# Building the sampling weights in six PE tiles of 32 rows by 64 columns, in place of 64x64 tiles in two rounds

## The chip, the cores and the metric

The kernel runs on one core of one Trainium2 chip. The metric is device time in microseconds, the median of several executions. The changed kernel and the kernel before compute the same.

## What is computed

The input is 32 images of 64 channels and 16 by 16 pixels. A normalisation comes first (each channel of an image is normalised together with the channel that resembles it least). Then come two layers of a deformable convolution, each followed by a batch normalisation, and at the end the residual is added. Of a layer this matters:

```python
off = make_offset(conv3x3(x, tm_w, tm_b), conv3x3(x, tr_w, tr_b))   # 9 taps, a (y, x) shift for each pixel
...
py = arange(H) + DY[k] + off_y ; px = arange(W) + DX[k] + off_x
y0 = floor(py); x0 = floor(px); wy = py - y0; wx = px - x0
cols = corner(y0, x0, (1-wy)*(1-wx)) + corner(y0, x0+1, (1-wy)*wx) \
     + corner(y0+1, x0, wy*(1-wx)) + corner(y0+1, x0+1, wy*wx)      # bilinear sample of every tap
return einsum('nckhw,ock->nohw', cols, w)
```

Outside the image a corner counts as zero. The gather with bilinear weights is done here as a product of matrices.

## The kernel before, in words

The 32 images are worked on as 16 pairs, in two layers, so there are 32 pair steps; `T` counts them. The 9 taps are taken in 3 blocks of 3 (`b` = 0, 1, 2), so there are 96 blocks in all. TensorE runs five kinds of work for a pair, each in a helper of its own:

- `conv(T)` (line 472): the 3x3 convolution that gives the offsets, 12 float32 matmuls in tiles of 128 rows by 32 columns.
- `places(T)` (line 481): two matmuls with 128x128 weights that spread the offsets to places of the taps. VectorE's `features` makes 32 numbers (FEATS) for each pixel, tap and half image out of them, and SyncE turns them by a DMA transpose into `feat_rows`. There the 128 partitions are four slots of 32 rows; the first three hold the three taps of a block, the fourth is zero.
- `build(T, b)` (line 496): for each of the three taps, the product of a mask (32 codes by 128 sources) and `feat_rows` (512 columns, float16) gives in PSUM, in `build_ps[:, j, :]` (one bank for each tap), a number for each source pixel and sampled pixel, from which one `Relu` makes the bilinear weight. Six matmuls of 512 columns.
- `weigh(T, b)` (line 510): the image times the convolution's weights, `z_ps`, 8 float32 matmuls of 192 columns.
- `sample(T, b)` (line 532): the sum over source pixels, weights `S` times `Z`, into `acc_ps`, 24 float32 matmuls of 256 columns.

`build`, `weigh` and `sample` all use tiles of 64 rows by 64 columns, of which four fit the array at once: row halves 0 and 1, column halves 0 and 1. A tap has only 32 rows of features. So before, a build tile reads 64 rows, two slots, and there are two masks: `masks[0]` is zero in the rows of slots 1 and 3, `masks[1]` in those of slots 0 and 2. Taps 0 and 1 both lie in row half 0, tap 2 lies in row half 1. The order of issue is tap 0 (half 0), tap 2 (half 1), tap 1 (half 0):

```python
for j in (0, 2, 1):
    rows = halves[j // 2]
    for c in range(2):
        mm = pe.matmul(build_ps[halves[c], j, :], masks[j % 2][rows, halves[c]],
                       feat_rows[rows, parity, b * 2 * HALVES:(b + 1) * 2 * HALVES, :], start=True, stop=True)
mm.then_inc(built, 1)
```

A float32 matmul shows as two MATMUL records and two LDWEIGHTS records in the trace, a float16 one as one of each. So a sample has 48 records, a weigh 16, a conv 24, a places 4, a build 6.

The order of the work is written out by hand, in `body`. For the pair step `T` TensorE's order is: build(T,1), weigh(T,1), conv(T+2), sample(T,0), build(T,2), weigh(T,2), places(T+2), sample(T,1), build(T+1,0), weigh(T+1,0), sample(T,2). The last two pairs of a layer have no conv and places. A build waits until ScalarE and VectorE have read the block before out of `build_ps`. ScalarE (line 370, taps 0 and 1) and VectorE (lines 717 and 719, tap 2) make `S` from `build_ps`; ScalarE also copies `z_ps` (line 363). VectorE adds up `acc_ps` after the third sample of a pair (lines 728 and 730).

Of the kernel before, what the change touches and what calls it, by code (L numbers as in the profile page):

```python
# [27 lines left out]
P = 128  # L28
# [17 lines left out]
BLOCK_TAPS = 3  # L46
# [3 lines left out]
FEATS = 32  # L50
# [3 lines left out]
SLOTS = 4  # L54
# [5 lines left out]
PLACE_SCALE = 32.0  # L60
# [10 lines left out]
              grid=(256 + HALF_PLACES, 256 + 3 * HALF_PLACES), iota=(256 + 3 * HALF_PLACES, 320 + 3 * HALF_PLACES))  # L71
CONST_COLS = 320 + 3 * HALF_PLACES
CODES = 16
CONST16_COLS = 2 * P + CODES


def wait(eng, sem, value):

    if isinstance(value, int) and value <= 0:
        return  # L80
    eng.wait_ge(sem, value)
# [14 lines left out]
def program(nc, x, consts, consts16, conv_w, conv_b, dcn_w, vecs, out):  # L96
# [3 lines left out]
    with ExitStack() as ctx:  # L100
        def sb(name, shape, dt=F32):
            return ctx.enter_context(nc.sbuf_tensor(name, shape, dt))

        def ps(name, shape, dt=F32):
            return ctx.enter_context(nc.psum_tensor(name, shape, dt))
# [6 lines left out]
        cst = sb("cst", [P, CONST_COLS])  # L112
        cst16 = sb("cst16", [P, CONST16_COLS], F16)
        wc = sb("wc", [P, 2, TAPS, TILE_COLS])
# [45 lines left out]
        build_ps = ps("build_ps", [P, BLOCK_TAPS, 512])  # L160
# [5 lines left out]
        fold = cst[:, CONSTS["fold"][0]:CONSTS["fold"][1]]  # L166
        combine = cst[:, CONSTS["combine"][0]:CONSTS["combine"][1]]
        grid = cst[:, CONSTS["grid"][0]:CONSTS["grid"][1]]
        masks = [cst16[:, 0:P], cst16[:, P:2 * P]]
        evens = cst16[:, 2 * P:CONST16_COLS].rearrange("p (n e) -> p n e", e=2)  # L170
        iota = cst[:, CONSTS["iota"][0]:CONSTS["iota"][1]]
        taken = feats[:, :, 0:BLOCK_TAPS, :]
        place_ps = side_ps[:, 1, 0:PLACES].rearrange("p (n h k) -> p n h k", h=HALVES, k=4 * BLOCK_TAPS)
# [1 line left out]
        halves = (slice(0, C), slice(C, P))  # L175
# [241 lines left out]
        def _(pe):  # L417
# [67 lines left out]
            def build(T, parity, b):  # L485

                if b == 0:
                    wait(pe, feats_turned, 16 * (T + 1))
                wait(pe, S_by_act, HALVES * (BLOCKS * T + b))
                wait(pe, S_by_dve, HALVES * (BLOCKS * T + b))  # L490
                pe.sem_inc(pe_gate, 1)

                for j in (0, 2, 1):
                    rows = halves[j // 2]
                    for c in range(2):
                        mm = pe.matmul(build_ps[halves[c], j, :], masks[j % 2][rows, halves[c]],  # L496
                                       feat_rows[rows, parity, b * 2 * HALVES:(b + 1) * 2 * HALVES, :], start=True, stop=True)
                mm.then_inc(built, 1)

# [37 lines left out]
            for layer in range(2):  # L537
                first = PAIRS * layer
                conv(first, 0, layer)
                places(first)  # L540
                weigh(first, 0, 0, layer)
                conv(first + 1, 1, layer)
                places(first + 1)
                build(first, 0, 0)

                def body(T, parity, index):
                    last = index == PAIRS - 1
                    has_second = index is None or index < PAIRS - 2
                    build(T, parity, 1)
                    weigh(T, parity, 1, layer)  # L550
                    if has_second:
                        conv(T + 2, parity, layer)
                    sample(T, parity, 0)
                    build(T, parity, 2)
                    weigh(T, parity, 2, layer)
                    if has_second:
                        places(T + 2)
                    sample(T, parity, 1)
                    if not last:
                        build(T + 1, 1 - parity, 0)  # L560
                        weigh(T + 1, 1 - parity, 0, layer)
                    sample(T, parity, 2)

                for_pairs(pe, first, body)
                pe.wait_ge(bn_dve, BN_OPS * layer + 1)
                pe.matmul(side_ps[:, 1, 0:2], fold, bmv[:, :], start=True, stop=True).then_inc(bn_folded, 1)
# [221 lines left out]
def shape_constants():  # L788

    import numpy as np  # L790
    part = np.arange(P)
    c = np.zeros((P, CONST_COLS), np.float32)

    def put(name, a):
        c[:, CONSTS[name][0]:CONSTS[name][1]] = a

    put("ident", np.eye(P))
    put("fold", part[:, None] % C == part[None, :] % C)
    combine = np.zeros((P, BLOCKS, 2, BLOCK_TAPS, 2, 2), np.float32)
    taps = np.arange(TAPS).reshape(BLOCKS, BLOCK_TAPS, 1)  # L800
    dy, dx = taps // 3 - 1, taps % 3 - 1
    for tile in range(P // TILE_COLS):
        for i in range(2):
            r = tile * TILE_COLS + i * OFFS
            for axis in range(2):
                combine[r + 2 * axis, :, i, :, axis, :] = dy
                combine[r + 2 * axis + 1, :, i, :, axis, :] = dx
                combine[r + 4 + axis, :, i, :, axis, :] = 1
    put("combine", PLACE_SCALE * combine.reshape(P, -1))
    grid = np.zeros((P, 2 * BLOCKS, HALVES, BLOCK_TAPS, 2, 2), np.float32)  # L810
    for h in range(HALVES):
        pixel = h * P + part
        grid[:, :, h, :, 0, :] = (pixel // W)[:, None, None, None]
        grid[:, :, h, :, 1, :] = (pixel % W)[:, None, None, None]
    grid[:, :, :, :, :, 1] -= 1
    put("grid", PLACE_SCALE * grid.reshape(P, -1))
    put("iota", np.arange(C))

    c16 = np.zeros((P, CONST16_COLS), np.float16)
    c16[:, 2 * P:] = np.repeat(2.0 * PLACE_SCALE * np.arange(8), 2)  # L820
    row, col = part // W, part % W
    m = np.zeros((FEATS, P), np.float32)
    for a in range(2):
        for n in range(4):
            m[ROW_CODES.start + 2 * n + a] = row == 2 * n + a
        for b in range(2):
            mine = (row % 2 == a) & (col % 2 == b)
            for n in range(4):
                m[COL_CODES.start + 8 * a + 2 * n + b] = 2.0 * (mine & (col == 2 * n + b)) - 2.0 * (mine & (col == 2 * (n + 4) + b))
            at = 2 * (1 - a) + 1 - b  # L830
            m[COARSE.start + at] = mine * WEIGHT_UNIT
            m[REST.start + at] = mine * WEIGHT_UNIT
    for j in range(SLOTS):
        at = j % 2 * P
        c16[j * FEATS:(j + 1) * FEATS, at:at + P] = m
    return c, c16


# [26 lines left out]
```

## Time and profile before

| | us |
|---|---|
| median of 3 runs | 491.69 (491.55 to 491.97) |
| the profiled execution, its own time | 492.47 |
| its span | 490.7 |
| PE matmul busy | 444.4 (91%) |
| DVE busy | 315.0 (64%) |
| ACT busy | 314.3 (64%) |
| granted clock of TensorE, mean | 0.942 |

The span is the time from the first to the last instruction of the profiled execution; what it lacks to the execution's own time lies around it. "Busy" of PE is the union of the modelled times of its matmuls: a matmul of the trace lasts until its results have left the array, so the next one begins before the last one has ended, and PE can look busy through a short pause. Where short pauses matter, the starts of the matmuls have to be read. The granted clock is 1.0 at 2.4 GHz and 0.5 at 1.2 GHz.

### The profile page before, as it was taken

The page shows a single profiled execution, that of the slowest core. Times are in us where ns is not written, and L with a number is a line of the kernel's source. Part 1 is how long each engine was busy: PE and PEld are TensorE (multiplying, and loading weights), DVE is VectorE, ACT ScalarE, POOL GpSimd, SP SyncE. Part 2 cuts the span into 40 slices and gives each one's busy share as a digit, 9 for nine tenths or more (in the row PEclk, how much of TensorE's full clock was granted, in tenths as well). Part 3 has the DMA queues.
Part 4 walks back from the last instruction along what each step waited for, and adds up shares of the span by engine and source line. Part 5 has one row for each costly group of instructions (what it writes and reads, how often), then busy time and mean ns, then how long its engine had stood idle before and what let it go on. Part 6 is the DMA issues. An engine that isn't in the chain of part 4 may idle for free.

```text
span 490.7 us, 18891 instructions
## 1 busy us (share of the span) xinstructions
PE 444.4 (91%) x7785; PEld 313.8 (64%) x7785; DVE 315.0 (64%) x861; ACT 314.3 (64%) x383; POOL 35.0 (7%) x73
## 2 busy tenths in 40 slices
PE   2865999999999999999965999999999999999990
PEld 1633677677666767677833677776777777777870
DVE  5545766666667666668424666667777666766536
ACT  3424666766667776666732576667776667766754
POOL 7100000000000000008000000000000000000000
PEclk9955999999999999999985799999999999999996
DMA  8102211111111111111001123311111011111105
GB/s 214 39 2 42 41 22 33 35 32 32 32 32 32 32 32 32 32 32 32 3 2 32 35 34 35 35 33 32 32 32 22 19 23 32 32 32 32 35 3 171
DMA packets 55360, 18.24 MB, mean 37 GB/s; under 512 B 50656, under 2 KB 55200, under 8 KB 55328
## 3 DMA queue, kind: packets, MB, share of 16 engines
q1 hardware_dynamic: 54912, 17.13, 17.5%
q0 software_dynamic: 416, 0.65, 0.6%
q8 instruction: 25, 0.41, 0.4%
q14 instruction: 7, 0.06, 0.0%
HBM read 3.09 MB, written 2.10 MB: 11 GB/s over the span
## 4 chain that ended last, share of the span: by engine, by line
PE 86%; DVE 6%; DMA 3%; ACT 2%; issue 2%; SPq 0%; DVEq 0%; ACTq 0%
PE acc_ps L532 53%; PE z_ps L510 12%; PE build_ps L496 8%; PE side_ps L472 8%; PE side_ps L481 4%; DMA feat_rows<-feats 2%; DMA xs<-in_x 1%; PE build_ps L431 1%; ACT raw L413 1%; PE acc_ps L441 1%; ACT S L370 0%; DVE feats L705 0%; DVE raw L586 0%; DVE S L719 0%; DVE flags L678 0%
## 5 line engine op out<-in xcount | busy, mean ns | idle before, releaser
L370 ACT ACTIVATE S<-build_ps,minus 128x1024 f32<-128x1024 f32 x192 | 203.4, 1110 | 127.9 <-PE build_ps L496 127.9
L532 PE MATMUL acc_ps<-S,Z 64*64 64x256 f32 x4608 | 276.2, 380 | 0.6 <-DVE raw L730 0.6
L532 PEld LDWEIGHTS acc_ps<-S,Z 64*64 64x64 f32 x4608 | 178.4, 133 | 65.1 <-issue 3.1
L717 DVE TENSOR_SCALAR S<-build_ps 128x512 f32<-128x512 f32 x96 | 65.9, 686 | 116.5 <-PE build_ps L496 116.5
L510 PE MATMUL z_ps<-wz,xflat 64*64 64x192 f32 x1536 | 107.6, 335 | 0.0
L510 PEld LDWEIGHTS z_ps<-wz,xflat 64*64 64x64 f32 x1536 | 73.7, 136 | 13.0 <-issue 0.3
L363 ACT ACTIVATE Z<-z_ps 128x768 f32<-128x768 f32 x96 | 77.6, 809 | 5.5 <-PE z_ps L510 5.5
L496 PE MATMUL build_ps<-feat_rows,cst 64*64 64x512 f16 x576 | 66.0, 387 | 10.6 <-DMA feat_rows<-feats 6.0
L719 DVE TENSOR_SCALAR S<-build_ps 128x512 f32<-128x512 f32 x96 | 65.4, 681 | 0.0
L472 PE MATMUL side_ps<-xpad,wc 128*32 128x256 f32 (+1 forms) x768 | 43.5, 365 | 4.8 <-ACT xpad L349 2.7
L496 PEld LDWEIGHTS build_ps<-feat_rows,cst 64*64 64x64 f16 x576 | 26.6, 108 | 27.1 <-issue 12.7
L472 PEld LDWEIGHTS side_ps<-xpad,wc 128*32 128x32 f32 x768 | 23.4, 119 | 29.0 <-issue 17.6
L299 POOL COPY xflat<-xpad 128x256 f32<-128x256 f32 x32 | 12.8, 402 | 407.7 <-PE z_ps L510 374.9
L728 DVE COPY raw<-acc_ps 128x256 f32 (+1 forms) x32 | 13.6, 424 | 22.4 <-PE acc_ps L532 22.4
L705 DVE TENSOR_TENSOR feats<-col_code,row_sign 128x288 f16<-128x288 f16 x64 | 26.3, 453 | 0.0
L481 PEld LDWEIGHTS side_ps<-cst,conv_sb 128*128 128x128 f32 x128 | 18.3, 207 | 11.1 <-issue 7.8
L481 PE MATMUL side_ps<-cst,conv_sb 128*128 128x72 f32 x128 | 23.1, 308 | 2.4 <-ACT conv_sb L358 2.4
L678 DVE TENSOR_TENSOR flags<-near,cst 128x1152 f16<-128x1152 f16 x32 | 24.1, 752 | 0.0
L358 ACT ACTIVATE conv_sb<-side_ps,bc 128x256 f32<-128x256 f32 x32 | 15.4, 481 | 7.2 <-PE side_ps L472 7.2
L724 DVE BATCH_NORM_STATS2 bstats<-raw (+1 forms) x32 | 13.7, 427 | 3.8 <-DVE raw L730 0.2
L664 DVE TENSOR_TENSOR place<-side_ps,cst 128x144 f32<-128x144 f32 x32 | 9.8, 307 | 9.4 <-PE side_ps L481 9.4
L431 PE MATMUL build_ps<-cst,raw 128*128 128x128 f32 x32 | 6.3, 339 | 9.8 <-DVE raw L586 9.8
(85 smaller groups left out, 213.3 us busy)
## 6 DMA issues: line engine op xcount, KB each, us to landing
xs<-in_x SPq DMA_DIRECT2D x4, 512.0 KB, 6.3
out<-raw SPq DMA_DIRECT2D x7, 256.0 KB, 2.5
wz<-in_dcn_w POOLq DMA_DIRECT2D x2, 288.0 KB, 5.6
feat_rows<-feats SPq DMA_TRANSPOSE x32, 3.7
out<-raw SPq DMA_DIRECT2D x2, 128.0 KB, 2.2
cst<-in_consts SPq DMA_DIRECT2D x1, 204.0 KB, 5.3
cst<-in_consts SPq DMA_DIRECT2D x1, 68.0 KB, 5.1
cst<-in_consts SPq DMA_DIRECT2D x1, 64.0 KB, 3.4
```

The costliest lines, as they stand in the source:

```text
L358: act.activation(conv_sb[:, :], side_ps[:, 0, :], ACT.Identity, bias=bc[:, layer:layer + 1]).then_inc(conv_copied, 1)
L363: act.activation(Z[:, (parity + b) % 2, :, :, :].rearrange("p i h c -> p i (h c)"), z_ps[:, :, 0:HALVES * BLOCK_COLS], ACT.Copy).then_inc( ...
L370: act.activation(S[:, (parity + b) % 2, half, 0:ACT_TAPS, :], build_ps[:, 0:ACT_TAPS, :], ACT.Relu, bias=minus2[:, :], scale=1.0 if half = ...
L472: mm = pe.matmul(side_ps[32 * g:32 * g + 32, 0, rows.start * W:rows.stop * W], wc[:, layer, k, :], xpad[parity][:, rows.start + dy:rows.st ...
L481: mm = pe.matmul(place_ps[:, :, h, :], conv_sb[:, h * P:(h + 1) * P], combine, start=True, stop=True)
L496: mm = pe.matmul(build_ps[halves[c], j, :], masks[j % 2][rows, halves[c]], feat_rows[rows, parity, b * 2 * HALVES:(b + 1) * 2 * HALVES, :] ...
L510: mm = pe.matmul(z_ps[halves[c], i, h * BLOCK_COLS:(h + 1) * BLOCK_COLS], xflat[parity][halves[i], pixels], wz[halves[i], layer, h, b * BL ...
L532: mm = pe.matmul(acc_ps[halves[i], g, 0:HW], Z[halves[g], slot, i, half, j * C:(j + 1) * C], S[halves[g], slot, half, j, i * HW:(i + 1) * ...
L678: ins = dve.tensor_tensor(flags[:, :, :, :].rearrange("p t a (n e) -> p (t a) n e", e=2), near[:, :, :, :].rearrange(by_axis).unsqueeze(2) ...
L705: ins = dve.tensor_tensor(taken[:, :, :, at:at + 8], col_code[:, :, :].rearrange(by_slot, j=BLOCK_TAPS), row_sign[:, :, a:a + 1].rearrange ...
L717: dve.tensor_scalar(S[:, slot, 0, ACT_TAPS, :], build_ps[:, ACT_TAPS, :], -2.0, 0.0, ALU.add, ALU.max).then_inc(S_by_dve, 1)
L719: dve.tensor_scalar(S[:, slot, 1, ACT_TAPS, :], build_ps[:, ACT_TAPS, :], 2.0, 0.0, ALU.add, ALU.min).then_inc(S_by_dve, 1)
```

## The change

The features and the product stay as they are. The matmuls of a build are now tiles of 32 rows by 64 columns, one slot of `feat_rows` each: tap 0 in rows 0 to 31, tap 1 in rows 32 to 63, tap 2 in rows 64 to 95, each in both column halves. The second mask is gone, and the one mask has no zero rows for another tap; the constants in float16 shrink from 272 to 144 columns. The number of matmuls (six a build) and their 512 columns stay, and so does the place of every build in TensorE's order; only the order of the taps inside one is now 0, 1, 2.

```diff
-CONST16_COLS = 2 * P + CODES
+CONST16_COLS = P + CODES
...
-        masks = [cst16[:, 0:P], cst16[:, P:2 * P]]
-        evens = cst16[:, 2 * P:CONST16_COLS].rearrange("p (n e) -> p n e", e=2)
+        masks = cst16[:, 0:P]
+        evens = cst16[:, P:CONST16_COLS].rearrange("p (n e) -> p n e", e=2)
...
                 pe.sem_inc(pe_gate, 1)
-
-                for j in (0, 2, 1):
-                    rows = halves[j // 2]
+                for j in range(BLOCK_TAPS):
+                    rows = slice(j * FEATS, (j + 1) * FEATS)
                     for c in range(2):
-                        mm = pe.matmul(build_ps[halves[c], j, :], masks[j % 2][rows, halves[c]],
+                        mm = pe.matmul(build_ps[halves[c], j, :], masks[rows, halves[c]],
                                        feat_rows[rows, parity, b * 2 * HALVES:(b + 1) * 2 * HALVES, :], start=True, stop=True)
                 mm.then_inc(built, 1)
...
-    c16[:, 2 * P:] = np.repeat(2.0 * PLACE_SCALE * np.arange(8), 2)
+    c16[:, P:] = np.repeat(2.0 * PLACE_SCALE * np.arange(8), 2)
...
-    for j in range(SLOTS):
-        at = j % 2 * P
-        c16[j * FEATS:(j + 1) * FEATS, at:at + P] = m
+    for j in range(BLOCK_TAPS):
+        c16[j * FEATS:(j + 1) * FEATS, 0:P] = m
```

## Rows read from the trace of the kernel before

**Rows 1.** The page: busy time, granted clock by slices, chain by engine.
```profile
PE 444.4 (91%) x7785; PEld 313.8 (64%) x7785; DVE 315.0 (64%) x861; ACT 314.3 (64%) x383; POOL 35.0 (7%) x73
...
PEclk9955999999999999999985799999999999999996
...
PE 86%; DVE 6%; DMA 3%; ACT 2%; issue 2%; SPq 0%; DVEq 0%; ACTq 0%
```
**Rows 2.** Waits: who waited for whom, us in total, times, longest us.
```profile
PE build_ps L496 <- DMA feat_rows<-feats: 6.0, 2, 3.1
PE build_ps L496 <- ACT S L370: 4.6, 2, 2.3
...
PE acc_ps L532 <- DVE raw L730: 0.6, 1, 0.6
...
ACT S L370 <- PE build_ps L496: 127.9, 96, 5.4
```
**Rows 3.** Chain of waits, one pair step: start us, us, what.
```profile
100.36 2.75 PE acc_ps L532 x48
103.11 0.37 PE build_ps L496 x5
103.48 0.70 PE z_ps L510 x15
104.18 0.59 PE side_ps L481 x4
...
107.53 0.37 PE build_ps L496 x5
...
112.27 1.11 PE side_ps L472 x24
113.38 2.75 PE acc_ps L532 x48
```
**Rows 4.** Timeline, sample(7,0) into build and weigh: start us, us, records.
```profile
102.72 0.40 PE L532 MATMUL acc_ps<-S,Z 64*64 64x256 f32 x4
102.93 0.40 PE L496 MATMUL build_ps<-feat_rows,cst 64*64 64x512 f16 x4
...
102.93 0.60 PE L496 MATMUL build_ps<-feat_rows,cst 64*64 64x512 f16 x6
...
103.15 0.39 PE L496 MATMUL build_ps<-feat_rows,cst 64*64 64x512 f16 x2
103.16 0.53 PE L510 MATMUL z_ps<-wz,xflat 64*64 64x192 f32 x6
```
**Rows 5.** Timeline, weigh into places (64x64 to 128x128 tiles).
```profile
103.49 0.69 PE L510 MATMUL z_ps<-wz,xflat 64*64 64x192 f32 x10
...
104.11 0.33 PE L481 MATMUL side_ps<-cst,conv_sb 128*128 128x72 f32 x1
```
**Rows 6.** Timeline, conv into sample (128x32 to 64x64 tiles), first two rounds.
```profile
112.87 0.51 PE L472 MATMUL side_ps<-xpad,wc 128*32 128x256 f32 x12
...
113.31 0.45 PE L532 MATMUL acc_ps<-S,Z 64*64 64x256 f32 x4
...
113.58 0.15 PEld L532 LDWEIGHTS acc_ps<-S,Z 64*64 64x64 f32 x4
```
**Rows 7.** Timeline of the setup, 128x64 into 128x128 tiles.
```profile
15.23 0.46 PE L441 MATMUL acc_ps<-S 128*64 128x64 f32 x9
...
15.62 0.33 PE L431 MATMUL build_ps<-cst,raw 128*128 128x128 f32 x1
```
**Rows 8.** One line's instructions (510, then 532): duration ns min/median/max.
```profile
L510 PE MATMUL z_ps<-wz,xflat x1536: 322/323/580, 32.2 to 471.7; 64*64 64x192 f32 x192
...
L532 PE MATMUL acc_ps<-S,Z x4608: 375/376/687, 48.2 to 476.9; 64*64 64x256 f32 x192
```
**Rows 9.** Timeline, layer 1 opening at the lower clock.
```profile
40.65 1.06 PE L496 MATMUL build_ps<-feat_rows,cst 64*64 64x512 f16 x6 [3.09 <-DMA feat_rows<-feats]
...
44.01 1.06 PE L496 MATMUL build_ps<-feat_rows,cst 64*64 64x512 f16 x6 [2.30 <-ACT S L370]
...
44.44 1.91 PE L510 MATMUL z_ps<-wz,xflat 64*64 64x192 f32 x16
```

## The prediction

> **What bounds the kernel now.** I read the page first. PE is busy 91% of the span and the chain that ended last is PE for 86% [rows 1]; ACT and DVE stand at 64%. The waits say the same from the other side: PE waited for DMA and ACT only twice each before a build, and once for DVE before a sample, 11.2 us in all, while ACT waited for a build all 96 times [rows 2]. So nothing but TensorE's own stream sets the pace between the openings of the layers, and a saving or a cost there lands in the time one for one. The chain over one pair step shows the stream without a break: conv, sample, build, weigh, places, sample and so on, 11.91 us from the sample at 100.36 to the conv at 112.27, 13.02 us from sample to sample [rows 3]. In it a build stands with 0.37 us and a weigh with 0.70.
>
> Next I read starts, since busy time can't show a pause this short. A sample's matmul lasts 376 ns [rows 8], but its rounds of four begin 0.21 to 0.22 us apart: 102.72, then the build's first round at 102.93 [rows 4]. I use 0.216 for a slot (twelve rounds make up most of a sample's 2.75). So a record lasts 0.16 us beyond its slot. A weigh's record of 323 ns [rows 8] then has a slot of 0.163, and its four slots, one after the other on each row half, make 0.65.
>
> **What is removed.** The build's first round (four records) holds taps 0 and 2; the second, from 103.15, holds tap 1 alone, in row half 0 [rows 4]. Row half 1 isn't idle then: the weigh's first records begin at 103.16 beside it, so the half that has two taps sets the pace. From the end of the sample's slots (102.93) to the end of the weigh's (103.49 + 0.69 less 0.16, so 104.02 [rows 4, 5]) are 1.09 us, which is 2 x 0.216 + 0.65. With three row groups side by side the second round is gone: **-0.216 us a block** in TensorE's stream, if nothing comes instead.
>
> **What is added.** Before, sample, build, weigh and sample all have 64x64 tiles, and build follows sample without a pause [rows 4]. Now each build is a stretch of 32x64 tiles between 64x64 ones, so each block has two more changes of tile shape. The trace shows three kinds of such a change. Weigh to places, 64x64 to 128x128: slots end at 104.02, the next matmul starts at 104.11, 0.09 us [rows 5]. Conv to sample, 128x32 to 64x64: 112.87 + 0.51 less 0.16 is 113.22, the next start is 113.31, 0.09 us [rows 6]. In the setup, where only the columns of the tile change, 128x64 to 128x128: 15.23 + 0.46 less 0.16 is 15.53, the next start is 15.62, again 0.09 us [rows 7]. So the pause is the same whichever side of the tile changes. Behind it the first round is longer: four records last 0.45 in place of 0.40, and the next loads of weights come at 113.58, 0.27 after the first start in place of 0.216 [rows 4, 6]. That 0.05 is the load of 64 columns, which in an unbroken stream is done ahead. **A change of shape costs 0.14 us.** No row shows a change in which only the rows of the tile differ. Its price is bounded by zero (as sample to build now) and by some 0.20 (the 0.09 and a load of 128 columns, twice 0.05). I take 0.14, since all three kinds that the trace has agree on the pause and the 64 columns match.
>
> Beside these are the offsets: records of a round begin 7 ns apart (four last 0.40 where one lasts 0.376 [rows 4, 8]). A shape change waits for the last of the sample's four, 0.02, the last of six begins 0.035 after the first, and the weigh's four start together instead of following the halves, 0.01.
>
> The sum of a block: 2 x 0.14 + 0.02 + 0.035 + 0.01 - 0.216 = **+0.13 us**. In the third block of a pair step, where sample(T,2) follows the weigh, the sum is the same: row half 1 runs ahead by a round before, but that lead is lost at the next conv, and half 0 sets the pace through it.
>
> **How many blocks pay.** Each layer opens at 1.2 GHz (granted clock 0.5, slices 3 and 4 and again after the middle [rows 1]) with two builds that PE waits for, DMA before the first and ACT before the second [rows 2, 9]. Those 4 blocks stand apart; 92 x 0.13 = **+12.0 us**.
>
> At an opening the lower clock makes a round of 512 columns 0.43 us. The first build lasts 1.06 [rows 9], comes after places (a shape change that is there already, in the shadow of the 3.09 wait), and loses 0.43 less 0.02 for the offsets: 0.41 earlier for ACT, and ACT's first S is what the second build waits for. The second build loses 0.43 too and has a change behind it, before the weigh at 44.44 in that stretch. No row gives its price at this clock; it lies between the 0.14 of the full clock and twice that, and I take 0.2: 0.43 - 0.03 - 0.2 = 0.20. Two openings: **-1.2 us**. At a layer's end, the steps without a conv, PE waits 0.55 for DVE's sum before a sample [rows 2]; the longer build and weigh before it come out of that wait: **-0.2 us** over both layers.
>
> At nothing I count: the mask's smaller load (32 KB less in the setup, behind the inputs), the order of the taps, ACT and DVE. A build reports done when its last matmul ends, at 0.43 + 0.16 after the sample before and 0.02 + 0.14 + 0.035 + 0.216 + 0.16 = 0.57 now, so ACT and DVE start at about the same time and have 0.13 us more a block. Should PE's stream be longer, nobody else is nearer to being late.
>
> **Sum:** 12.0 - 1.2 - 0.2 = +10.6 on the profiled execution's 492.47, so 503.1. That execution lies 0.78 above the median of the runs shown; against 491.69 it is **502.3 us**, slower by 2.2%. What a measurement of this kernel can tell from no change is about 0.2%, 1.0 us.
>
> **The rule on the other side.** The Trainium skill, TensorEngine Tiling (Array Packing), Key Properties, has it that a change of the tiling mode drains the engine, not one of the tile alone. By that rule a 32x64 build between 64x64 work pays twice, as in my sum; the trace agrees for the shapes it holds, with 0.09 us. Its Theoretical Speedup table gives a contraction of 32 rows four tiles at once in place of two, and by that alone the sum would be that of the first rival.
>
> **The rivals.**
> *No pause where only the rows of the tile change, or one too short to matter.* For it: the columns stay 64, and conv and places, the shapes with a pause, all use 128 rows, so they need both row halves at once. Against it: the setup's change, where the 128 rows stay and only the columns change, pauses the same 0.09 [rows 7]. Then a block saves 0.216 less 0.02: 92 x -0.2 = -18.4, the openings -1.6, so 471.7: faster by 4%. It decides as soon as a change costs under (0.216 - 0.065) / 2 = 0.075 us. Chance 0.13.
> *The pause is there, but weights are loaded in its shadow*, since a set can be loaded behind the one in use: each change 0.09, a block 0.18 + 0.065 - 0.216 = +0.03, 2.8 less 1.4 at the openings: 493.1, at the edge of no change. Against it: the 0.05 after every change seen [rows 6]. Chance 0.08.
> *The three row groups don't run side by side*: a third row group waits for the first two, and a second round comes back: +0.216 more a block, 92 x 0.216 = +19.9: 522. For it: rounds with more than two row groups are in no row. Against it: the two halves here run side by side freely, build beside weigh at 103.16 [rows 4]. The Trainium skill, TensorE: Matmul & The Clock Gate, Part 3, gives 3.07 times for four tiles of 32 rows, so this page speaks against it; no run shown has such tiles. Chance 0.06.
> *The granted clock falls in the steady part*, since the pauses thin the stream: it fell only after waits of some us before, and stayed full with the four changes a pair step that are there. Each pair step at 1.2 GHz would cost 13 us more. Chance 0.03.
>
> **How the numbers follow.** The forecast has 0.70: 502.3, with 497 to 511 as its own range (a change for 0.11, 60 ns less a block, to 0.19, 100 ns more; and the lower clock of layer 2's opening, which may end up to 2 us sooner or later because the layer starts later). The second rival lies just below it at 493. So the range that holds 8 in 10 is 492.5 to 511; it leaves out the first rival and the two expensive ones. Faster by over 0.2% is the first rival and a tail of the second: 0.15. Within 0.2%: 0.04, from the second. Slower: 0.81.
>
> **What would show it.** Right: the last start of a sample and the first of the build lie 0.11 to 0.12 beyond a slot apart, six build records begin within 0.04 us and last 0.05 longer in the first ones than 0.376, the weigh starts about 0.14 after their slots, and its first round lasts 0.05 longer; a pair step takes 13.4 in place of 13.02 us; ACT's wait for builds grows from 127.9 by about 12. Wrong: the build's records start one slot behind the sample's, with the step at 12.4; or the build's six records fall in two rounds; or the slices of the granted clock fall in the middle of a layer. Another sort of miss would be a shape change that costs more than 0.2 us.

## The result and the profile after

The changed kernel takes 497.81 us (four runs, 496.94 to 499.33) against 491.73 before (491.55 to 491.97): 1.27% slower, the ratio with its 95% interval 1.0127 [1.0098, 1.0155]. The forecast was 502.3 in a range of 492.5 to 511, slower with a chance of 0.81. The sign and the mechanism came out; the size is 6.1 us where 10.6 were forecast.

The page of the changed kernel, its lines on busy time, granted clock and chain by engine:

```profile
PE 450.2 (91%) x7785; PEld 287.0 (58%) x7785; DVE 316.0 (64%) x861; ACT 314.2 (63%) x383; POOL 34.8 (7%) x73
...
PEclk9955999999999999999985799999999999999995
...
PE 87%; DVE 6%; DMA 3%; ACT 2%; issue 2%; SPq 0%; DVEq 0%; ACTq 0%
```

Against [rows 1] nothing has changed in kind: TensorE's stream is the bound, the clock is full in the middle of both layers. The waits of the changed kernel (who waited for whom, us in total, times, longest):

```profile
PE build_ps L495 <- DMA feat_rows<-feats: 6.7, 2, 3.7
PE build_ps L495 <- ACT S L370: 4.6, 2, 2.3
...
PE acc_ps L531 <- DVE raw L729: 0.4, 1, 0.4
...
ACT S L370 <- PE build_ps L495: 133.2, 96, 5.2
```

PE waits for nothing that it did not wait for before [rows 2]; ACT waits 5 us longer for builds, 133.2 in place of 127.9. So the 6 us lie inside TensorE's own stream. The chain of the changed kernel over one pair step (start us, us, what):

```profile
106.42 0.59 PE side_ps L481 x4
...
113.51 0.34 PE build_ps L495 x6
113.86 0.81 PE z_ps L509 x16
114.67 1.11 PE side_ps L472 x24
115.78 2.75 PE acc_ps L531 x48
118.53 0.34 PE build_ps L495 x6
118.88 0.81 PE z_ps L509 x16
119.69 0.37 PE side_ps L481 x2
```

`places` begins at 106.42 and again at 119.69, so a pair step takes 13.27 us where it took 13.02 [rows 3], and 13.4 was forecast. The chain counts a build as 0.34 in place of 0.37 and a weigh as 0.81 in place of 0.70: the build is hardly shorter, though it has one round less, and the weigh is longer. Where the pauses lie is read from the starts. The timeline of the changed kernel around one build, from the last round of a sample to places:

```profile
104.87 0.40 PE L531 MATMUL acc_ps<-S,Z 64*64 64x256 f32 x4
105.19 0.12 PEld L495 LDWEIGHTS build_ps<-feat_rows,cst 32*64 32x64 f16 x6 [0.39 <-issue]
105.19 0.42 PE L495 MATMUL build_ps<-feat_rows,cst 32*64 32x512 f16 x6
...
105.54 0.39 PE L509 MATMUL z_ps<-wz,xflat 64*64 64x192 f32 x3
...
106.35 0.33 PE L481 MATMUL side_ps<-cst,conv_sb 128*128 128x72 f32 x1
```

Before, the build's first round began 0.21 us after the sample's last one, at 102.93 [rows 4]. Now 0.32 us lie between them (104.87 to 105.19). All six matmuls begin at once and last 0.42 together: one round, as meant. The weigh begins 0.35 after them in place of beside their second round [rows 4]. From the sample's last round to `places` it was 102.72 to 104.11, 1.39 us [rows 4, 5] (1.395 with the third digit); it is 104.87 to 106.35, 1.48.

Where the span of the profiled execution grew (490.7 to 497.4, +6.8 before rounding), by the starts of the layers and their first and last samples behind `conv` or `places`: setup up to the first `conv` +1.1 (it starts at 29.5 in place of 28.4), the two openings -0.5 and -0.6, the 80 blocks between them +3.9 in layer 1 and +2.4 in layer 2, the layers' ends +0.2 and +0.3. The setup's part is most likely not the change's: runs 2 and 3 below have the changed kernel's setup, and their first `conv` starts at 28.2 and 28.5. The profiled execution is also the longest of the four; the others are 0.9 to 2.4 us shorter.

### The profile page after: what moved, and what is told of

Same layout as the page of the kernel before. It is cut to its first block, busy times and chain, and to the rows that moved or that the text cites. A ratio compares the mean times of both kernels' runs of the same rounds, so it can differ in the third digit from the quotient of the medians.

```text
span 497.4 us, 18891 instructions
## 1 busy us (share of the span) xinstructions
PE 450.2 (91%) x7785; PEld 287.0 (58%) x7785; DVE 316.0 (64%) x861; ACT 314.2 (63%) x383; POOL 34.8 (7%) x73
## 4 chain that ended last, share of the span: by engine, by line
PE 87%; DVE 6%; DMA 3%; ACT 2%; issue 2%; SPq 0%; DVEq 0%; ACTq 0%
PE acc_ps L531 51%; PE z_ps L509 15%; PE side_ps L472 8%; PE build_ps L495 7%; PE side_ps L481 4%; DMA feat_rows<-feats 1%; DMA xs<-in_x 1%; PE build_ps L431 1%; ACT raw L413 1%; PE acc_ps L441 1%; ACT S L370 0%; DVE feats L704 0%; DVE bstats L593 0%; DVE flags L677 0%; DVE raw L585 0%
## 5 line engine op out<-in xcount | busy, mean ns | idle before, releaser
L370 ACT ACTIVATE S<-build_ps,minus 128x1024 f32<-128x1024 f32 x192 | 203.3, 1110 | 133.2 <-PE build_ps L495 133.2
L531 PE MATMUL acc_ps<-S,Z 64*64 64x256 f32 x4608 | 269.2, 380 | 0.4 <-DVE raw L729 0.4
L531 PEld LDWEIGHTS acc_ps<-S,Z 64*64 64x64 f32 x4608 | 172.2, 133 | 66.2 <-issue 2.0
L509 PE MATMUL z_ps<-wz,xflat 64*64 64x192 f32 x1536 | 87.3, 344 | 0.0
L509 PEld LDWEIGHTS z_ps<-wz,xflat 64*64 64x64 f32 x1536 | 50.5, 136 | 24.3 <-issue 21.8
L495 PE MATMUL build_ps<-feat_rows,cst 32*64 32x512 f16 x576 | 40.8, 408 | 11.3 <-DMA feat_rows<-feats 6.7
L495 PEld LDWEIGHTS build_ps<-feat_rows,cst 32*64 32x64 f16 x576 | 11.5, 102 | 48.0 <-issue 48.0
```

The costliest lines, as they stand in the source:

```text
L370: act.activation(S[:, (parity + b) % 2, half, 0:ACT_TAPS, :], build_ps[:, 0:ACT_TAPS, :], ACT.Relu, bias=minus2[:, :], scale=1.0 if half = ...
L495: mm = pe.matmul(build_ps[halves[c], j, :], masks[rows, halves[c]], feat_rows[rows, parity, b * 2 * HALVES:(b + 1) * 2 * HALVES, :], start ...
L509: mm = pe.matmul(z_ps[halves[c], i, h * BLOCK_COLS:(h + 1) * BLOCK_COLS], xflat[parity][halves[i], pixels], wz[halves[i], layer, h, b * BL ...
L531: mm = pe.matmul(acc_ps[halves[i], g, 0:HW], Z[halves[g], slot, i, half, j * C:(j + 1) * C], S[halves[g], slot, half, j, i * HW:(i + 1) * ...
```

## The experiments

Each was measured next to the kernel before on the same chip; that one stood at 492.0 to 492.3 in those runs. Ratios are to it, with their 95% interval. A pair step is the time from one start to the same place in the next pair.

**1. Two changes of shape, no round saved.** The kernel before, with each tap in one 64x128 tile:

```diff
-                    for c in range(2):
-                        mm = pe.matmul(build_ps[halves[c], j, :], masks[j % 2][rows, halves[c]],
+                    mm = pe.matmul(build_ps[:, j, :], masks[j % 2][rows, :],
...
```

> The kernel before with its two masks and its two rounds, but each tap of a build is one matmul in a 64x128 tile in place of two in 64x64 tiles. So it adds two changes of tile shape a block and takes no round away. Theory (a change of shape costs a pause of about 0.09 us and the load of the first weights): per block 0.02 + 0.09 + 0.05 going in and 0.08 + 0.05 coming out, about +0.29 us, 96 blocks, +26 us: 515 to 520. Rival (the shape change is free, and what the changed kernel loses lies in the 32-row tiles themselves): within 2 us of the kernel before.

515.08 us, ratio 1.0487 [1.0462, 1.0512]: +23 us, or 0.24 for each of the 96 blocks; in layer 1, between the opening and the end, 40 blocks took 10.9 us more, 0.27 each. The timeline of this kernel, going into one build and coming out of another:

```profile
105.20 0.40 PE L531 MATMUL acc_ps<-S,Z 64*64 64x256 f32 x4
105.53 0.11 PEld L495 LDWEIGHTS build_ps<-feat_rows,cst 64*128 64x128 f16 x3 [0.39 <-issue]
105.53 0.39 PE L495 MATMUL build_ps<-feat_rows,cst 64*128 64x512 f16 x2
...
100.55 0.38 PE L495 MATMUL build_ps<-feat_rows,cst 64*128 64x512 f16 x1
...
100.85 0.39 PE L509 MATMUL z_ps<-wz,xflat 64*64 64x192 f32 x3
```

In: 105.20 to 105.53, 0.33, with no 32-row tile in the kernel, against 0.32 with them. Out: the second round's slot ends at 100.55 + 0.38 less 0.16, so 100.77, and the weigh starts 0.08 later (0.089 with the third digit, as everywhere below where 0.08 is the difference of rounded times). This rules out the rival that the 32-row tiles are what costs: the change of shape alone has the price, and without a saved round it is all loss. The sum was again a little too high (0.29 a block expected, 0.27 read): the two matmuls last 0.39 together where one alone lasts 0.38, so the load of 128 float16 columns holds them up by 0.01, not 0.05.

**2. The same rows, fewer and wider tiles.** The changed kernel with 32x128 tiles, three matmuls a build:

```diff
-                    for c in range(2):
-                        mm = pe.matmul(build_ps[halves[c], j, :], masks[rows, halves[c]],
+                    mm = pe.matmul(build_ps[:, j, :], masks[rows, :],
...
```

> The changed kernel with three matmuls in 32x128 tiles a build in place of six in 32x64 tiles. Theory: the pauses going in and out stay; the last of three begins 0.02 us sooner than the last of six, the first load has 128 columns in place of 64 (0.05 against 0.025 us): within 1.5 us of the changed kernel (496 to 499.5). Rival (the number of tiles or of matmuls is what costs): clearly faster than the changed kernel, 3 us or more.

496.05 us, 1.0088 [1.007, 1.0107]; 1.8 below the changed kernel, where up to 1.5 was expected. The intervals of the two overlap, so the times alone don't tell them apart, but the difference is what the starts give: the timeline of this kernel, last round of a sample, build, weigh,

```profile
103.40 0.40 PE L530 MATMUL acc_ps<-S,Z 64*64 64x256 f32 x4
...
103.73 0.39 PE L494 MATMUL build_ps<-feat_rows,cst 32*128 32x512 f16 x3
...
104.05 0.38 PE L508 MATMUL z_ps<-wz,xflat 64*64 64x192 f32 x2
```

has 0.65 from the sample's last round to the weigh, where the changed kernel has 0.67. 96 x 0.02 = 1.9. The pauses themselves stay.

**3. A change of shape saved by the place of the build.** The changed kernel, with the builds of blocks 1 and 2 behind weigh, next to conv and places:

```diff
-                    build(T, parity, 1)
                     weigh(T, parity, 1, layer)
+                    build(T, parity, 1)
...
-                    build(T, parity, 2)
                     weigh(T, parity, 2, layer)
+                    build(T, parity, 2)
```

> The changed kernel with the builds of blocks 1 and 2 behind weigh in place of ahead of it, so that they stand next to conv and places, which change the shape anyway: three changes in place of four in each of these two stretches of a pair step. Theory: 0.09 + 0.05 us saved twice in each of some 30 pair steps, -8.5 us against the changed kernel: about 489.5, below the kernel before. Rival (a build costs what it costs wherever it stands, by its tiles): 498. Second rival (ScalarE, which makes S before it copies Z, is late with Z, and TensorE waits before a sample or a weigh): more than 498, with waits of PE on ACT in the trace.

490.59 us, 0.9972 [0.9956, 0.9988]: 7.2 below the changed kernel and 1.5 below the one before, with the same tiles and the same work. The timeline, weigh, build, places:

```profile
102.32 0.51 PE L509 MATMUL z_ps<-wz,xflat 64*64 64x192 f32 x8
102.75 0.12 PEld L495 LDWEIGHTS build_ps<-feat_rows,cst 32*64 32x64 f16 x6 [0.28 <-issue]
102.75 0.41 PE L495 MATMUL build_ps<-feat_rows,cst 32*64 32x512 f16 x6
...
103.09 0.33 PE L481 MATMUL side_ps<-cst,conv_sb 128*128 128x72 f32 x1
```

The weigh's slots end at 102.32 + 0.51 less 0.16, so 102.67, the build starts 0.08 later; there is no pause ahead of the weigh any more. The chain gives the pair step (start us, us, what):

```profile
102.17 0.65 PE z_ps L509 x16
102.82 0.34 PE build_ps L495 x6
103.17 0.59 PE side_ps L481 x4
...
110.26 0.65 PE z_ps L509 x16
110.91 0.34 PE build_ps L495 x6
111.25 1.11 PE side_ps L472 x24
...
115.11 0.65 PE z_ps L509 x16
```

From 102.17 to 115.11 are 12.94 us, against 13.27 for the changed kernel; a weigh ahead of a moved build is back at 0.65. The step gained 0.33 where 0.28 was expected: by the starts each moved build saves 0.16, which is the pause of 0.09, the load of 0.05 and the 0.02 by which the last of a sample's four starts behind the first. The total gained less than 8.5 us: against the changed kernel the layers' ends became 1.6 and 1.2 us longer. It isn't for want of a `conv` beside the moved builds, since run 4 loses as much there without any change of shape. The rival that a build costs what it costs wherever it stands is out. The second rival, that ScalarE is late with Z, does not hold between the openings and the ends, where no wait for Z is seen (0.6 us in all, at the ends), but run 4 shows that it has a part in what the ends lose.

**4. The move alone.** The kernel before with the same move, as a control.

> The kernel before, with 64x64 tiles in two rounds, and the same move of the builds of blocks 1 and 2 behind weigh: a control for the move. Theory: no change of shape is gained or lost, row half 0 has the same work in each stretch: within 1 us of 491.7. Rival (the move itself helps or hurts, by what waits for build or Z): as much faster or slower as the changed kernel is by its move.

494.53 us, 1.006 [1.0041, 1.0079]: 2.5 us above the kernel before, where at most 1 was expected; so a miss, and on the other side from the third run. Its chain shows that the steady part is not the reason (start us, us, what):

```profile
100.40 2.75 PE acc_ps L532 x48
103.15 0.65 PE z_ps L510 x16
103.80 0.42 PE build_ps L496 x6
...
112.31 1.11 PE side_ps L472 x24
113.42 1.65 PE acc_ps L532 x25
```

100.40 to 113.42 is 13.02, as before [rows 3]. What is lost lies at the layers' ends (+1.8 and +1.6 us) and in the first samples, which start earlier and run longer at 1.2 GHz (3.27 and 3.94 us in place of 2.45 and 3.40); the openings give 1.1 and 1.8 back. At an end no `conv` or `places` gives ScalarE time: it makes the two halves of S, then copies Z, and the weigh starts behind that copy. The timeline near the end of layer 1:

```profile
243.10 1.11 ACT L370 ACTIVATE S<-build_ps,minus 128x1024 f32<-128x1024 f32 x1
...
244.09 0.81 ACT L363 ACTIVATE Z<-z_ps 128x768 f32<-128x768 f32 x1
...
245.05 0.39 PE L510 MATMUL z_ps<-wz,xflat 64*64 64x192 f32 x4 [0.16 <-ACT Z L363]
```

PE's waits for Z (1.3 us) and for VectorE's sum (1.2 in place of 0.6) in the trace make up about 2 of the 3.4 us; the rest isn't traced to a cause. So the gain of the third run isn't the move's.

**5. Each build in the shape that is cheap where it stands.** 32x64 tiles, behind weigh, for blocks 1 and 2 where a conv or places follows; 64x64 in two rounds, ahead of weigh, everywhere else:

```diff
-                    build(T, parity, 1)
-                    weigh(T, parity, 1, layer)
+                    if has_second:
+                        weigh(T, parity, 1, layer)
+                        build(T, parity, 1, rows32=True)
+                    else:
+                        build(T, parity, 1)
+                        weigh(T, parity, 1, layer)
...
-                    rows = halves[j // 2]
+                    rows = slice(j * FEATS, (j + 1) * FEATS) if rows32 else halves[j // 2]
```

> Each build in the shape that is cheap where it stands: the builds of blocks 1 and 2 in 32x64 tiles and behind weigh, next to conv and places, where the shape changes anyway (one round saved, one change added); block 0 and the steps without a conv as in the kernel before. Theory: per moved build -0.216 + 0.02 + 0.035 + 0.09 + 0.02 - 0.02 = -0.07 us, twice in some 28 pair steps, -3.9, and about -1 at the two openings: 486 to 488.5. Rival (the move costs by itself what the control showed, 2 us and more): 490 to 492.

486.82 us, 0.9888 [0.9873, 0.9903], faster than before by 5.4 us. The chain gives the pair step (start us, us, what):

```profile
61.25 2.75 PE acc_ps L532 x48
64.00 0.65 PE z_ps L510 x16
64.65 0.34 PE build_ps L496 x6
...
74.11 2.08 PE acc_ps L532 x33
```

That is 12.86 us in place of 13.02, so 0.08 for each moved build (0.07 expected) and 4.5 us for the 28 pair steps that have them. Most of the rest goes with the move: the openings are 1.5 and 2.2 us shorter and the first samples behind them 1.0 and 0.8 longer, much as in run 4. The 32-row tiles, which made the kernel slower, make it faster where only one change of shape is added for a round.

**6. The saving without any change of shape.** All tiles stay 64x64; the taps are laid out so that block 1 has two taps in row half 1, where block 0 has two in half 0. The nine taps of a half image lie in nine successive slots, and a table says which tap goes where:

```diff
+POSITIONS = ((0, 1, 2), (3, 6, 4), (5, 8, 7))
...
                 for j in (0, 2, 1):
-                    rows = halves[j // 2]
+                    third, slot = divmod(POSITIONS[b][j], SLOTS)
+                    rows = halves[slot // 2]
...
```

> All tiles stay 64x64, no change of shape is added, but the taps are laid out so that block 0 has two taps in row half 0 and block 1 has two in row half 1 (block 2 two in half 0). Blocks 0 and 1 stand in one stretch without a change of shape. Theory (the fuller row half sets the pace, and a lead of the other half is kept until the next change of shape): three rounds in place of four on either half in that stretch, -0.216 us in some 29 pair steps, -6.3: 485 to 486.5. Rival (a build costs its two rounds wherever its taps lie, by the order of issue): 491 to 493.

486.8 us, 0.9883 [0.9868, 0.9898], 5.5 us below the kernel before and 0.3 above the range that was expected. The timeline of this kernel at a block 1, behind the sample that follows block 0:

```profile
111.32 0.60 PE L536 MATMUL acc_ps<-S,Z 64*64 64x256 f32 x6
...
111.55 0.38 PE L500 MATMUL build_ps<-feat_rows,cst 64*64 64x512 f16 x2
...
111.55 0.60 PE L500 MATMUL build_ps<-feat_rows,cst 64*64 64x512 f16 x6
...
112.73 0.42 PE L474 MATMUL side_ps<-xpad,wc 128*32 128x256 f32 x4
```

At 111.55 two matmuls of the build start on one half while the other half starts the sample's last round; the lead of block 0 has lasted through the whole sample, and the build's two taps on that half use it up. The same place in the kernel before, from the sample's round of 110.59 to the conv:

```profile
110.59 0.60 PE L532 MATMUL acc_ps<-S,Z 64*64 64x256 f32 x6
...
112.20 0.42 PE L472 MATMUL side_ps<-xpad,wc 128*32 128x256 f32 x4
```

That is 1.61 us before, and 1.41 here (111.32 to 112.73). A pair step, sample to sample, is 12.82 us where it was 13.02 (the chain: 101.09 to 113.91): one round saved.

**7. Its control.** The same layout and access patterns, with `POSITIONS = ((0, 1, 2), (4, 5, 3), (6, 7, 8))`, so that block 1 has two taps in row half 0 again (and block 2, which stands alone between changes of shape, has two in half 1).

> The layout, the access patterns and the order of issue of the balanced kernel, but with two taps of block 1 in row half 0, as block 0 has them (block 2 two in half 1): the control for it. Theory: as the kernel before, within 1 us of 491.7. Rival (it was the layout that made the balanced kernel differ): as that one.

492.6 us, 1.0006 [0.9997, 1.0015]: as the kernel before, with a pair step of 13.03 us. It was the balance, not the layout.

**8. Both together.** The balanced kernel, with block 2 in 32x64 tiles behind weigh, next to places:

> The balanced kernel, with the builds of block 2 in 32x64 tiles and behind weigh, next to places. Theory: both gains add up, -0.216 - 0.07 a pair step, 28 to 29 of them: 483 to 485. Rival (only one of them counts, as ScalarE copies Z after S and makes the next sample wait): 485.5 or more, with waits on Z in the trace.

485.26 us, 0.9856 [0.9837, 0.9876], between the theory's 485 and the rival's 485.5, and its interval overlaps that of run 6; by the times alone the second gain isn't shown. The trace shows it: a pair step is 12.74 us (the chain has it from 100.46 to 113.21), 0.07 less than in run 6, and both gains stand in it, 0.28 in all. PE didn't wait for Z; it waited 2.2 us for VectorE's sum before samples, where the balanced kernel waited 1.5, and that is part of what the total lacks.

**9 and 10. The wider tile in these.** Runs 5 and 8, with three 32x128 matmuls for the moved builds.

> The mixed kernel with three 32x128 matmuls in place of six 32x64 ones in the moved builds of blocks 1 and 2. Theory (from the runs before: going in costs less, since the load of 128 float16 columns holds up the first matmul by 0.01 us in place of 0.02 and three matmuls begin closer together than six, 0.02 us a build in all): 56 builds, -1.1 us: 485 to 486.5. Rival (the shape next to conv and places doesn't matter): 486.8 as before, within 0.5.

> The balanced kernel with block 2 moved, with three 32x128 matmuls in place of six 32x64 ones in the moved builds. Theory: 28 builds by 0.02 us, -0.6: 484 to 485. Rival: 485.3 unchanged, which this measurement would hardly tell apart.

485.94 us, 0.9872 [0.9851, 0.9894], and 485.0 us, 0.9857 [0.9838, 0.9877]. Both medians lie on the expected side by what was expected or less, but the intervals overlap those of runs 5 and 8, so the times don't tell them apart. The pair steps of the traces do: 12.82 in place of 12.86, and 12.72 in place of 12.74, 0.02 for each moved build. Runs 8 and 10 are the fastest, 1.4% below the kernel before.

## Why the prediction was right, and where its size was off

**What bounds the kernel.** Right. No kind of wait of PE was added, and ACT waits longer for builds.

**The round removed.** Right: six matmuls in one round (0.42 for all of them), so three row groups do run side by side, and that rival is out. At the lower clock the opening's first build went from 1.06 [rows 9] to this, in the changed kernel's timeline:

```profile
41.70 0.65 PE L495 MATMUL build_ps<-feat_rows,cst 32*64 32x512 f16 x6 [3.74 <-DMA feat_rows<-feats]
...
44.67 0.65 PE L495 MATMUL build_ps<-feat_rows,cst 32*64 32x512 f16 x6 [2.32 <-ACT S L370]
```

It is 0.41 shorter, the forecast number, and the two openings gave 1.1 us for a forecast 1.2. The second build with its change of shape, guessed at 0.2 for the lower clock, comes out too: the `conv` behind it starts 0.61 and 0.58 us earlier in its opening, where 0.61 was forecast.

**The change of shape.** The mechanism was right: there is a pause where only the rows of the tile change (64 to 32 and back), and it has the 0.09 us of the other kinds. Experiment 1 shows its cost without the round, experiments 3 and 4 that taking one away pays. The first rival (no pause) needed 471.7 us and is out. The second (loads in the shadow of the pause) is out too: for float32 the load stands behind the pause in full, and for float16 less than half of the assumed 0.05 does.

**The size.** The step that was off is the sum of a block, +0.13 us. The starts give +0.087 where `conv` or `places` follows the weigh (1.395 to 1.482) and +0.076 where a sample does (1.297 to 1.373), so 0.083 in the mean; the sum took the third kind to be the same as the others. Two of its terms were mis-sized, taken from rows with float32 weights and with 64x64 tiles, since the trace before had no such build behind a change of shape at the full clock:

- the load going into the build: 0.05 was taken from the float32 loads behind conv [rows 6]; a build's weights are float16, and its matmuls last 0.399 in place of 0.376, so 0.023. That is 0.027 a block.
- the start of the last of six: 0.035 was taken from starts 7 ns apart; the six begin at 105.195 to 105.212, 0.017 in all. That is 0.018 a block.

0.13 less 0.045 is 0.085. The other terms hold. Coming out, the float32 weigh does pay its 0.09 and 0.05: six matmuls' slots end at 105.212 + 0.023 + 0.213 = 105.448, the weigh starts at 105.540, and its first round lasts 0.051 longer than the next.

With 0.083 for 92 blocks the forecast's own sum is 7.6 - 1.2 - 0.2 = +6.2, and the medians differ by 6.1. The signs that were named came in kind and smaller: the pair step is 13.27, not 13.4; the build's first records last 0.023 longer, not 0.05; ACT's wait for builds grew by 5.3, not 12. And 497.81 lies only 0.8 inside the 497 to 511 of the forecast's own branch. In the profiled execution the 80 blocks between the openings and the ends gave 6.3 where 80 x 0.083 is 6.6; the difference fits the clock. Before, the first two microseconds of layer 2's first sample ran at 1.2 GHz, which costs 1.0; in the changed kernel none did there, but 1.2 us of the first sample in layer 1 did, which costs 0.6.

**The clock.** The rival of a fall in the steady part is out: the granted clock is full between the openings and the ends of both layers, as before.

**The rule.** The Trainium skill, TensorEngine Tiling (Array Packing), Key Properties, has it that a change of the tiling mode drains the engine. The trace agrees for the change of rows alone, with the 0.09 us above, which no row before had shown. The section gives no price, and the price is what decided here.

## What to carry to other kernels

A smaller tile that saves a round has to be set against the changes of shape that it adds. Here 0.216 us saved against two changes, 0.11 going in and 0.14 coming out, is a loss; against one it is a gain. So put such work next to other work that changes the shape anyway. Where two row halves carry unequal work without a change of shape between, count the rounds on each half over the whole unbroken stretch, and balance there before reaching for another tile. When a price is read from a row, take it from a row of the same element type; more than half of an error of 4.5 us here was a float32 load put in for a float16 one.

## What the runs showed of the hardware

- A change of tile shape stops the stream for 0.09 us at 2.4 GHz whether rows, columns or both change (64 to 32 rows, 64 to 128 columns, and the kinds of [rows 5 to 7]). The first matmuls behind it last longer, by what of their load isn't hidden: 0.051 us for 64 float32 columns (the weigh), 0.023 for 64 float16 columns (the changed build), about 0.01 for 128 float16 columns (0.387 us in run 1 and 0.384 in run 2, in place of 0.376). That 128 columns cost less than 64 was not expected. The records of the loads agree: 93 ns in run 1 and 90 in run 2, against 102 for the 64 float16 columns of the changed kernel and 133 for 64 float32 ones.
- The Trainium skill, TensorE: Matmul & The Clock Gate, Weight-path perf modes — Fast Weight Load (FWL) and DoubleRow, has it that a fast load needs 128 weights and a type other than float32. The order of the two float16 loads agrees with that. It doesn't explain why 64 float16 columns take less than 64 float32 ones; that stays open.
- The row halves of the array keep their own pace: in a stretch of 64x64 tiles a row half that had one round less starts the next work a round (0.216 us) earlier, and keeps this lead through the 12 rounds of a sample until the next change of shape. Run 6 gains its 0.20 us a pair step from it, and run 7 shows that nothing is gained when both blocks load the same half.
- The records of a round start 7 ns apart in 64x64 tiles (104.870 to 104.890 for four) and 3.4 ns apart in 32x64 ones (105.195 to 105.212 for six).
